# Late scan factors staged as single pieces, a reordered preparation of the scan, and y gated inside the down stage

## What was changed

It has three parts.

1. The late range of each factor is stored once per piece into two new DRAM buffers (late_rows, late_delta); SyncE later copies from these to the rows of eight terms, memory to memory, between the loads of steps 3 to 12. ScalarE's wait before block 1 is now for the stores of the pieces alone.
2. VectorE's preparation is reordered (the products delta*x are interleaved with the cuts, and four of the five dx groups are cut by VectorE alone), dx is turned into PSUM banks 3 to 7, ScalarE starts block 0's exponentials before the late cuts are done, and GpSimd splits the late range of B behind the window products of step 3.
3. y is gated two chunks ahead inside the down stage, VectorE's loop over it is unrolled, three products of the shared expert go into the stage's drain, and w1 is loaded earlier.

```diff
-        b_rest = at(0, THALF * P).rearrange("p (t n) -> p t n", t=THALF)
-        dx_rest = at(2432, THALF * P).rearrange("p (t n) -> p t n", t=THALF)
-        delta_rest = at(14336, T).rearrange("p (i l q) -> p i l q", i=2, l=L)
+        b_rest = [at(0, 4 * P).rearrange("p (t n) -> p t n", t=4),
+                  home(9984, (THALF - 4) * P).rearrange("p (t n) -> p t n", t=THALF - 4)]
+        dx_rest = [home(15584 + n * 512, 512).rearrange("p (t n) -> p t n", t=4) for n in range(2)]
+        delta_rest = [at(14336, 2 * 9 * PAIRS).rearrange("p (i l q) -> p i l q", i=2, q=PAIRS),
+                      at(28160, 2 * (L - 9) * PAIRS).rearrange("p (i l q) -> p i l q", i=2, q=PAIRS)]
...
+        def pe_shared_up(pe, s, up_w, g):
+
+            if g >= 3:
+                pe.wait_ge(s["shared_relu"], g - 2)
+            pe_up(up_w, (E8 + g % 4) * P, ds(g // 4 * CH, CH),
+                  5 + g % 3).then_inc(s["shared_up"], 1)
+
+        def pe_shared(pe, s, up_w, dn_w, begun=0):
 
             for g in range(2 * 4 + 2):
-                if g < 8:
-                    if g >= 3:
-                        pe.wait_ge(s["shared_relu"], g - 2)
-                    pe_up(up_w, (E8 + g % 4) * P, ds(g // 4 * CH, CH),
-                          5 + g % 3).then_inc(s["shared_up"], 1)
+                if begun <= g < 8:
+                    pe_shared_up(pe, s, up_w, g)
...
-        DX_BANKS = (0, 1, 2, 3, 7)
+        DX_BANKS = (3, 7, 4, 5, 6)
...
+            def keep_late_rows(which, parts):
+
+                _, _, t0, t1 = RANGES[1]
+                for half in range(2):
+                    n = late_end(half, t1)
+                    sp.dma_start(late_rows[which, half, :, :, 0:(n - t0) * P],
+                                 parts[64 * half:64 * half + 64, :, t0:n, :].rearrange("p k t n -> p k (t n)")
+                                 ).then_inc(factors_out, 16)
+
+            def keep_late_delta():
+
+                l0, l1, _, _ = RANGES[1]
+                for i in range(2):
+                    sp.dma_start(late_delta[:, :, i, :],
+                                 delta_part[:, :, i, l0:l1, :].rearrange("p k l q -> p k (l q)")
+                                 ).then_inc(delta_out, 16)
+
+            def spread_rows(which, half, t0, t1):
+
+                first = RANGES[1][2]
+                n = late_end(half, t1)
+                rows = late_rows[which, half, :, :, (t0 - first) * P:(n - first) * P]
+                for k0, k1 in TOP_TERMS:
+                    got = bc(rows[:, k0 // 3, :], 1, k1 - k0) if which else rows[:, 0:k1 - k0, :]
+                    sp.dma_start(rows_dram[which, half, :, k0:k1, t0 * P:n * P], got).then_inc(factors_out, 16)
...
+            store_b()
             sp.wait_ge(piece_cut, 3)
-            store_delta(0)
+            store_delta()
             sp.wait_ge(zeros_set, 4)
             sp.wait_ge(delta_out, 16 * 6)
             load_delta(0)
-            sp.wait_ge(piece_cut, 8)
-            store_dx(0)
+            sp.wait_ge(piece_cut, 7)
+            store_dx()
             load_delta(1)
             sp.wait_ge(factors_out, 16 * 12)
             for t in range(INJ):
                 load_inject(t)
-            sp.wait_ge(piece_cut, 6)
-            store_delta(1)
+            sp.wait_ge(piece_cut, 9)
+            keep_late_delta()
             sp.wait_ge(b_split, 8)
-            store_b(1)
-            sp.wait_ge(piece_cut, 16)
-            store_dx(1)
+            keep_late_rows(1, b_part)
+            sp.wait_ge(piece_cut, 25)
+            keep_late_rows(0, dx_part)
             for t in range(INJ, L):
                 if t == 8:
-                    sp.wait_ge(factors_out, 16 * 24)
+                    sp.wait_ge(factors_out, 16 * 28)
+                if t == 22:
+                    sp.wait_ge(factors_out, 16 * 40)
                 load_inject(t)
-                if t % BLK == 3 and t // BLK + 2 < NBLK:
-                    if t == 3:
-                        sp.wait_ge(delta_out, 16 * 12)
+                if t == 3:
+                    sp.wait_ge(delta_out, 16 * 8)
+                    spread_delta()
+                if t == 4:
+                    sp.wait_ge(delta_out, 16 * 14)
+                    load_delta(2)
+                    sp.wait_ge(factors_out, 16 * 16)
+                if 4 <= t < 8:
+                    spread_rows(1 - (t - 4) // 2, t % 2, 4, 11)
+                if 9 <= t < 13:
+                    spread_rows(1 - (t - 9) // 2, (t - 9) % 2, 11, THALF)
+                if t % BLK == 3 and 3 < t and t // BLK + 2 < NBLK:
...
-            sp.wait_ge(scan_h, NCH + 2)
             sp.dma_start(w1s, w1).then_inc(ffn1_in, 16)
+            sp.wait_ge(y_gated, NCH)
...
+            def split_b(r):
+
+                _, _, t0, t1 = RANGES[r]
+                ts, rest = slice(t0, t1), b_rest[r]
+                pool.wait_ge(b_biased, 2 if r == 0 else 8)
+                nc.gpsimd.tensor_copy(b_part[:, 0, ts, :], rest).then_inc(b_split, 1)
                 pool.wait_ge(b_split, 4 * r + 1)
-                nc.gpsimd.tensor_tensor(b_rest[:, ts, :], b_rest[:, ts, :], b_part[:, 0, ts, :],
+                nc.gpsimd.tensor_tensor(rest, rest, b_part[:, 0, ts, :], ALU.subtract).then_inc(b_split, 1)
+                pool.wait_ge(b_split, 4 * r + 2)
+                nc.gpsimd.tensor_copy(b_part[:, 1, ts, :], rest).then_inc(b_split, 1)
+                pool.wait_ge(b_split, 4 * r + 3)
+                nc.gpsimd.tensor_tensor(b_part[:, 2, ts, :], rest, b_part[:, 1, ts, :],
                                         ALU.subtract).then_inc(b_split, 1)
-                pool.wait_ge(b_split, 4 * r + 2)
-                nc.gpsimd.tensor_copy(b_part[:, 1, ts, :], b_rest[:, ts, :]).then_inc(b_split, 1)
-                pool.wait_ge(b_split, 4 * r + 3)
-                nc.gpsimd.tensor_tensor(b_part[:, 2, ts, :], b_rest[:, ts, :], b_part[:, 1, ts, :],
-                                        ALU.subtract).then_inc(b_split, 1)
-
-
+
+            split_b(0)
...
             for t in range(L):
+                if t == 4:
+                    pool.wait_ge(piece_cut, 25)
+                    split_b(1)
...
             pe.wait_ge(dx_ready, NQ)
+            pe.wait_ge(b_biased, 8)
...
-                    pe.wait_ge(piece_cut, 6 + 2 * k + 1)
                     g, r = k // 2, k % 2
                     for e in range(4):
                         mm = nc.tensor.matmul(ps[:, k, e * BT:(e + 1) * BT], a_stat[64 * r:64 * r + 64, g, e, :],
@@ -1197,8 +1257,7 @@
                     mm.then_inc(made, 1)
                 else:
                     make_quad(0, k)
-            pe.wait_ge(piece_cut, 15)
-            pe.wait_ge(b_biased, 6)
+            pe.wait_ge(piece_cut, 25)
...
+                if isinstance(k, int) and k >= NCH:
+                    pe.wait_ge(ffn0_in, 32)
+                    pe_shared_up(pe, MOE["moe0"], up0s, k - NCH)
 
             pe.wait_ge(zeros_set, 5)
             staged(pe, pe_down, 3)
 
 
             pe_turn_logits(pe, MOE["moe0"])
-            pe.wait_ge(ffn0_in, 32)
-            pe_shared(pe, MOE["moe0"], up0s, dn0s)
+            pe_shared(pe, MOE["moe0"], up0s, dn0s, begun=3)
...
-            act.wait_ge(piece_cut, 16)
-            act.wait_ge(b_split, 8)
+            act.wait_ge(dx_ps, 5)
+            act.wait_ge(b_split, 4)
...
-                                act.wait_ge(delta_out, 16 * 12)
-                                act.wait_ge(factors_out, 16 * 24)
+                                act.wait_ge(delta_out, 16 * 8)
+                                act.wait_ge(factors_out, 16 * 16)
...
+            multiply_x(0)
+            multiply_x(1)
+            cut_first(0, 0)
+            multiply_x(2)
+            multiply_x(3)
+            dve.wait_ge(piece_copied, 3)
+            cut_last(0)
+            cut_first(1, 3)
+            ts, got, rest = turned(0)
+            dve.wait_ge(piece_copied, 6)
+            nc.vector.tensor_tensor(rest, got, dx_part[:, 0, ts, :], ALU.subtract).then_inc(piece_cut, 1)
+            dve.wait_ge(piece_copied, 7)
+            nc.vector.tensor_tensor(dx_part[:, 2, ts, :], rest, dx_part[:, 1, ts, :],
+                                    ALU.subtract).then_inc(piece_cut, 1)
+            l0, l1, _, _ = RANGES[1]
+            dve.wait_ge(piece_cut, 5)
+            nc.vector.tensor_copy(delta_part[:, 1, :, l0:l1, :], delta_rest[1]).then_inc(piece_cut, 1)
+            dve.wait_ge(piece_cut, 8)
+            cut_last(1)
+            for k in range(1, 5):
+                ts, got, rest = turned(k)
+                dve.wait_ge(dx_ps, k + 1)
+                nc.vector.tensor_copy(dx_part[:, 0, ts, :], got).then_inc(piece_cut, 1)
+                dve.wait_ge(piece_cut, 4 * k + 6)
+                nc.vector.tensor_tensor(rest, got, dx_part[:, 0, ts, :], ALU.subtract).then_inc(piece_cut, 1)
+                dve.wait_ge(piece_cut, 4 * k + 7)
+                nc.vector.tensor_copy(dx_part[:, 1, ts, :], rest).then_inc(piece_cut, 1)
```

(122 more changed lines are left out.)

## The computation

```python
def _L0_attn_ref(up_x, W_up, b_up, conv_w, conv_b, W_delta, b_delta, W_B, b_B, W_C, b_C, A_log, D_skip, W_down, b_down):
    u = up_x @ W_up + b_up
    left, right = jnp.split(u, 2, axis=-1)
    ...
    x = jax.nn.silu(conv)
    delta = jax.nn.softplus(x @ W_delta + b_delta)
    Bm = x @ W_B + b_B
    Cm = x @ W_C + b_C
    A = -jnp.exp(A_log)
    dA = jnp.exp(delta[..., None] * A)
    dBx = delta[..., None] * Bm[:, :, None, :] * x[..., None]

    def step(h, inputs):
        dA_t, dBx_t, C_t = inputs
        h = dA_t * h + dBx_t
        y_t = jnp.einsum('bdn,bn->bd', h, C_t)
        return (h, y_t)
    ...
    y = jnp.swapaxes(ys, 0, 1) + D_skip * x
    gated = y * jax.nn.silu(right)
    return gated @ W_down + b_down
```

## The kernel as it stood

| what | before |
|---|---|
| median time (3 executions) | 1148.17 us |
| the profiled execution | 1147.44 us, span 1145.6 us |
| busy: TensorE / VectorE / ScalarE / GpSimd | 926.5 / 666.4 / 509.1 / 305.4 us |
| 182 to 210 us: busy TensorE / VectorE / ScalarE / GpSimd | 0.08 / 2.40 / 0.00 / 1.27 us, DMA share 0.95, 224 GB/s |
| DMA in the slice that starts at 172 us (of the page's 40) | 247 GB/s |
| ScalarE's exponentials: longest wait for a store to factor_rows | 30.2 us |
| late stores to factor_rows / delta_rows | 12 of 7.4 MB / 6 of 3.6 MB in the trace's DMA issues (11,008 KB in all) |
| 210 to 496 us (steps of the scan) | VectorE busy 243.7 us, DMA share 0.26, 65 GB/s |

### Profiler output for the unedited kernel

How to read it: one execution, slowest core, us unless ns; L and a number is a source line. 1 busy time by engine, 2 the same in 40 slices (tenths; PEclk the granted TensorE clock), 3 DMA queues, 4 the chain that set the end, 5 groups by cost and what they waited for, 6 DMA issues and landing times.

```text
span 1145.6 us, 17578 instructions
## 1 busy us (share of the span) xinstructions
PE 926.5 (81%) x5861; PEld 587.7 (51%) x5862; DVE 666.4 (58%) x1161; ACT 509.1 (44%) x1028; POOL 305.4 (27%) x361
## 2 busy tenths in 40 slices
PE   8997262577777777669899999989999997459896
PEld 6774230233332333235677777757666674336564
DVE  1533834588888898875455445437777783313332
ACT  1227371577778877514322222234445432223332
POOL 5912921133333331000000000035444330422222
PEclk9998656798899988989999999979999997579999
DMA  6292369522222121352521211000000000522230
GB/s 235 93 328 85 106 174 247 129 49 50 53 49 52 35 53 30 119 216 110 229 86 53 75 42 42 0 1 1 1 1 0 0 1 10 221 97 82 79 95 25
DMA packets 92706, 96.07 MB, mean 84 GB/s; under 512 B 64350, under 2 KB 78687, under 8 KB 90976
## 3 DMA queue, kind: packets, MB, share of 16 engines
q1 hardware_dynamic: 89904, 87.91, 25.2%
q0 software_dynamic: 2736, 7.30, 1.7%
HBM read 61.57 MB, written 34.59 MB: 84 GB/s over the span
## 4 chain that ended last, share of the span: by engine, by line
PE 63%; ACT 12%; DVE 10%; issue 6%; SPq 4%; DMA 3%; another core or an unknown queue 0%; POOL 0%; ACTq 0%; DVEq 0%; POOLq 0%
PE ps L554 8%; PE ps L612 8%; PE ps L1173 6%; ACT mem L1601 5%; PE ps L1055 4%; PE ps L1457 4%; PE ps L1473 4%; PE ps L1370 3%; PE ps L1304 3%; PE ps L1133 3%; SPq L814 2%; ACT mem L1626 2%; PE ps L1326 2%; PE ps L1140 2%; DVE mem L1904 2%
## 5 line engine op out<-in xcount | busy, mean ns | idle before, releaser
L1012 POOL TENSOR_TENSOR mem<-mem,sm 128x296 f32<-128x296 f32 x128 | 87.1, 714 | 352.6 <-ACT mem L1691 312.5
L1601 ACT ACTIVATE mem<-ps 128x512 f32<-128x512 f32 x288 | 153.9, 634 | 42.8 <-DMA factor_rows<-mem 30.2
L990 POOL TENSOR_SCALAR mem<-mem,sm 128x16 f32<-128x16 f32 x148 | 102.9, 718 | 203.3 <-PE ps L1173 203.3
L1133 PE MATMUL ps<-mem 64*128 64x128 bf16 x1140 | 92.0, 230 | 53.5 <-ACT mem L1601 44.2
L1133 PEld LDWEIGHTS ps<-mem 64*128 64x128 bf16 x1140 | 55.9, 99 | 121.6 <-ACT mem L1601 103.7
L1912 DVE TENSOR_TENSOR ps<-mem 128x512 f32<-128x512 f32 x144 | 93.5, 695 | 42.0 <-ACT mem L1626 41.5
L554 PE MATMUL ps<-mem 128*128 (+1 forms) x384 | 108.6, 413 | 0.6 <-DVE mem L527 0.6
L1626 ACT ACTIVATE mem<-ps 128x512 f32<-128x512 f32 x148 | 82.3, 607 | 54.0 <-PE ps L1140 53.8
L1173 PE MATMUL ps<-mem 128*32 128x512 f32 x592 | 87.3, 663 | 22.1 <-issue 13.6
L1904 DVE TENSOR_TENSOR mem<-mem 128x1024 f32<-128x1024 f32 x72 | 87.7, 1218 | 25.0 <-ACT mem L1601 25.0
L1140 PE MATMUL ps<-mem 64*128 64x512 bf16 x296 | 76.7, 421 | 31.6 <-DVE ps L1912 21.6
(11 more groups left out here) (230 smaller groups left out, 1605.6 us busy)
## 6 DMA issues: line engine op xcount, KB each, us to landing
mem<-gates SPq DMA_DIRECT2D x7, 1184.0 KB, 6.0
mem<-in_w SPq DMA_DIRECT2D x2, 4096.0 KB, 17.7
slots<-mem SPq DMA_DIRECT2D x1, 6682.0 KB, 23.7
mem<-slots SPq DMA_DIRECT2D x26, 257.0 KB, 2.6
mem<-in_patches SPq DMA_DIRECT2D x7, 864.0 KB, 4.5
mem<-factor_rows SPq DMA_DIRECT2D x296, 16.0 KB, 1.8
mem<-factor_rows SPq DMA_DIRECT2D x37, 128.0 KB, 2.3
mem<-delta_rows SPq DMA_DIRECT2D x9, 512.0 KB, 4.5
```

Source lines behind the costliest of these rows:

```text
L990: nc.gpsimd.tensor_scalar(c_win4[:, t % SLOTS * 2 + r, :, w0:w0 + 8].rearrange("p j (x i) -> p j x i", i=2)[:, :, :, i], c_all[:, r * 16:r ...
L1133: mm = nc.tensor.matmul(ps[:, ring_bank(at_), e * BT:(e + 1) * BT], a_stat[64 * r:64 * r + 64, g, e, :], delta_in[b % 2][64 * r:64 * r + 6 ...
L1601: nc.scalar.activation(decay_slots[b % 2][:, :, 4 * k:4 * k + 4], ps[:, ring_bank(at_), :].rearrange("p (e t) -> p t e", e=4), ACT.Exp).th ...
```

## Expected

The prediction took the kernel to be bound by ScalarE's wait for the late stores, 30.2 us idle before the second block of decays. Its terms, 27 - 4 + 5 + 2 = 30 us, gave 1118 us, range 1107 to 1131.

## Measured

Faster: a run takes 3.7% less time than it did.

| | before | after |
|---|---|---|
| median time | 1147.87 us (1146.85 to 1149.83, 4 runs) | 1106.2 us (1102.52 to 1108.03, 4 runs) |
| ratio, with 95% interval | | 0.9631 [0.9602, 0.966] |
| span of the profiled execution | 1145.6 us | 1100.6 us |
| ScalarE's wait for the late stores | 30.2 us | 4.9 us |
| HBM read / written | 61.57 / 34.59 MB | 72.84 / 38.82 MB |

The change takes 41.7 us off the median.

What follows compares the result with a forecast made beforehand.

Steps and rivals of the forecast that it cites:

- the staging: Late stores before block 1's exponentials: 4.2 MB written instead of 11.3; with the reordering, ScalarE resumes near 183, 27 us less.
- the reordered preparation: VectorE's work before the late stores: first dx cut some 6 us earlier, last cut at 155 us.
- The new limit: Late stores: GpSimd's late split starts after VectorE's last cut at 155 and ends near 168; remaining stores end near 183.
- The cost of the copies: Memory-to-memory spread to eight terms beside the scan: in-order SyncE waits for it, 4 us subtracted.
- Block 2's deltas: Loads behind the copies in SyncE's queue: arrive near 215 us, about when they are wanted.
- The strongest way to the other side: Copies at half rate or slower hold back injections and deltas: 1153 us; chance of slower 0.04.
- The down stage: End of the scan: six of eight gating chunks moved into the pipeline, 5 us; shared up products into its drain, 2.

## Looking back

### Why the prediction was wrong in size and right in direction

**The main cause of the gain is the staging, and that mechanism was right.** The forecast was that writing three pieces (4.2 MB) instead of eight terms (11.3 MB), together with a reordered preparation, would let ScalarE start block 1's exponentials 27 us sooner, near 183 us. Put into the kernel before alone, the staging moves block 1's first exponential from 210.71 to 184.56 us, 26.2 us earlier, and the kernel takes 1122.43 us instead of 1146.93 beside it (ratio 0.9782). Taken out of the changed kernel, it costs 20.7 us, and the wait returns at 33.3 us. So staging alone came to within 2 us of what was forecast for both together.

**The step that failed is the reordered preparation.** The forecast had no term for VectorE's operations getting shorter: it moved the first cut of dx 6 us earlier, and put VectorE's last cut at 155 us and GpSimd's split behind it at 168. Measured: the first cut came 16.2 us earlier (143.68 to 127.47), the last cut ended at 142.3 and the split at 153.8. The durations of before were not the operations' own. Its eight operations for delta and delta*x took 16.9 us because GpSimd's split ran beside them; one of 0.76 us took 4.38 us beside a GpSimd operation of 4.22. The change moves that split behind VectorE's cuts, and the same eight take 6.4 us: 10.5 us that the sum did not have. The 6 us of the reordering itself were about right: with the split put back in front, the first cut still came 5.5 us earlier than before. Two runs isolate the overlap. With the split alone held back, the kernel before took 1139.8 us instead of 1147.78 (ratio 0.9933); with the split alone put back in front, the changed kernel took 1116.16 us, 10.0 more, and block 1's exponentials began at 179.97, 3 us from the forecast. The Trainium skill states the rule in "SBUF — State Buffer", section "Who interferes with whom": a VectorE instruction with two SBUF inputs contends with a GpSimd instruction that reads SBUF. That section of the Trainium skill calls the port pair that the two share an exclusive lock. These traces agree: 4.38 us beside 4.22.

**The steps between the kernels give the whole shift.** The start of block 1's exponentials went from 210.71 to 184.56 us with the staging alone (26.2), to 179.97 with the reordering and the late split still in front (4.6), and to 169.41 with the split moved (10.6). The part in the down stage lies behind this point.

**The miss adds up.** Block 1's exponentials were forecast near 183 us and came at 169.4, 13.6 earlier. The last cut was 12.7 us earlier than forecast: 10.5 from the contention; of the other 2.2, a cast of 1792 columns is 0.6 (1.09 us on VectorE, 1.70 on ScalarE before), and the rest was not separated. The split itself took 11.5 us instead of 13.0, since it too ran undisturbed. The stores took 15.6 us from 153.8 where 15 were forecast. That agreement is in part luck: 2.9 MB at the stated 225 to 247 GB/s are 12 to 13 us. What left in fact were all 4.2 MB, from 152.08 to 169.4, since SyncE reached the late delta only then, behind the loads of injections.

**The new limit was named only in part.** The forecast made GpSimd's split the one limit for the late stores. In the trace of the changed kernel it was nearly a tie: SyncE was through with the loads ahead of them and with the late delta at 153.3, and waited 0.4 us for the split. SyncE's loads hang on the first dx pieces: with the split put back in front, the first cut and SyncE's arrival at the late stores (162.89 instead of 152.08) both came 10.8 us later. So VectorE's quicker operations brought both limits forward.

**The rows that gave it away were in the profile of before.** A mean of 1218 ns stands on its page for a VectorE operation of 1024 columns, while the groups by shape (98 to 212 us) gave 2306 and 2038 ns for 592 columns. The same groups have the same operation in the same shape, ahead of the split, at a third of the time:

```profile
L1848 DVE SCALAR_TENSOR_TENSOR mem<-mem 128x592 f32<-128x592 f32 x4 | 3.1, 776 | 12.1 <-ACT mem L1545 12.1
```

So something else was in those numbers. The forecast took only GpSimd's side of the overlap from these groups.

**The cost of the copies was 0.4 to 3.4 us, where 4 were subtracted.** The forecast took 4 us off for SyncE's waits on the copies beside the scan. From the start of block 1's exponentials to the first gating operation the changed kernel takes 291.8 us and the kernel before 288.4; with staging alone it is 288.8, and the changed kernel with the terms stored at once, so without copies, takes 289.0, 2.8 less. One place shows in the trace: the chain of waits of the changed kernel runs through SyncE's queue with the six copies of delta, up to a load of injections issued at 180.11 that needed 6.91 us, against 2.3 in the median. TensorE waited 1.6 us for it, until 187.07. Block 2's deltas did not arrive near 215 us: SyncE issued that load at 185.45, after waiting 4.8 us for the copies, and TensorE did not wait for it. The strongest way to the other side, copies at half the rate, did not happen: the six copies of delta, 3,584 KB written, were issued from 170.6 us and through by 185.4, some 240 GB/s.

**The down stage was forecast at 7 us and gave 5.1** (51.1 to 46.1 between the first gating and the first shared down product; undone alone, 4.3 came back there, and over all traces with and without the part it is 3 to 5). The mean granted clock of TensorE was 0.90 there before and 1.00 after, and what it contributes was not separated. The start is 6.0 us sooner, as the gating left it, but a chunk inside the pipeline now takes longer. In the chain of waits before (470 to 560 us) TensorE sets the pace, 4.28 us a chunk:

```profile
518.57 1.09 PE ps L490 x4
...
522.85 1.09 PE ps L490 x4
...
527.13 1.09 PE ps L490 x4
```

In that of after (430 to 515 us) VectorE and ScalarE in turn set it, 4.9 to 5.1 us a chunk, with the gating (L2035) inside the chain:

```profile
472.06 0.45 DVE mem L2035
...
476.96 0.45 DVE mem L2035
...
482.05 0.45 DVE mem L2035
...
487.05 0.45 DVE mem L2035
```

On the whole time this part stays within the uncertainty: with it undone the changed kernel took 1108.52 us, ratio 0.965 against 0.9631, and the intervals overlap.

**The rest of the span:** of the 45.0 us between the two profiled executions, 37.9 lie ahead of the first gating, 5.1 in the down stage, and 2.0 behind it (595.4 to 593.4 us), where the program is the same. In the other runs that last stretch varied from 590.4 to 597.6 us, so the 2.0 are not the change's.

### What to carry to other kernels

When a change moves work of GpSimd or VectorE, first compare each operation's mean with the same kind of operation elsewhere in the page, per column; where it is far above, its duration belongs to the overlap and not to the operation, and the sum must use the undisturbed one. Where a buffer must be emptied before an engine may go on, write each byte once and multiply it later beside work that leaves the transfer engines idle, and look at what stands behind those copies in the same queue. Work that is moved from ahead of a pipeline into it pays in full only as long as the engine that takes it does not become the one that sets the pace.

### What the runs showed of the hardware that was not expected

VectorE and GpSimd excluded each other over whole instructions, in the pairs seen here: with two inputs in SBUF on VectorE's side, 0.76 us became 4.38 beside a GpSimd operation of 4.22 us. GpSimd's side grew less, 3.82 to 4.22 us for 128x1920 and 1.78 to 2.2 to 2.3 us for the casts. Short GpSimd operations did little harm: beside the window products of 128x16, VectorE's four operations for delta*x took 764 ns in the mean in the changed kernel, and it was GpSimd that slowed down: beside VectorE's operations for delta it took 1.40 and 1.47 us for one product, against a median of 0.34 over all 148. Copies from DRAM to DRAM in rows of 1792 bytes ran at some 240 GB/s written, the rate at which the stores from SBUF had run (224 to 247 GB/s).
